# A layer of attention and FFN in one launch: x in four transfers, and new orders of every engine's work

### What is the reference?

```python
def reference(x, Wq, bq, Wk, bk, Wv, bv, gamma, beta, w_gate, w_up, w_down):   # x: 8 x 512 x 128
    x = x + attn(layernorm(x), Wq, bq, Wk, bk, Wv, bv, gamma, beta)
    x = x + ffn(layernorm(x), w_gate, w_up, w_down)
    return x

def attn(x, ...):                       # linear attention
    q = gelu(x @ Wq.T + bq) + 0.21
    k = gelu(x @ Wk.T + bk) + 0.21
    v = x @ Wv.T + bv
    z = 1.0 / (einsum('bhnd,bhd->bhn', q_heads, k_heads.mean(axis=2)) + 1e-6)
    kv = einsum('bhnd,bhne->bhde', rope(k) * n**-0.5, v * n**-0.5)
    res = einsum('bhnd,bhde->bhne', rope(q), kv) * z[..., None] + x
    return (res - mean(res)) / sqrt(var(res) + 1e-12) * gamma + beta

def quant(t):                           # per 16 values of the last axis
    scale = max(max(abs(t)) / 6.0, 1e-12)
    return nearest_of(0, 0.5, 1, 1.5, 2, 3, 4, 6)(abs(t / scale)) * sign(t) * scale

def ffn(x, w_gate, w_up, w_down):       # hidden size 352
    h = silu(quant(x) @ quant(w_gate).T) * (quant(x) @ quant(w_up).T)
    return quant(h) @ quant(w_down).T
```

### Which lines change?

x comes in four transfers of one tile (64 KB) and no longer in two of a pair (128 KB). SyncE issues tiles 0 and 2, ACT tiles 1 and 3, and DVE waits for both tiles of a pair. Beyond that no step is added or removed: each engine's list is put in a new order. The hunks that follow are the whole diff.

```diff
@@ -314,7 +314,8 @@
 
         @block.sync
         def _(sp):
-            sp.dma_start(pair(x_in, 0), pair(x_rows, 0)).then_inc(x_loaded[0], 16)
+            for j in range(PAIRS):
+                sp.dma_start(x_in[:, PAIR * j], x_rows[:, PAIR * j]).then_inc(x_loaded[j], 16)
             sp.dma_start(bias_rows[:, :], bias_rows_in).then_inc(bias_rows_loaded, 16)
             sp.dma_start(w_kv[:, :], w_kv_in).then_inc(w_kv_loaded, 16)
             sp.dma_start(pack[:, :], pack_in).then_inc(pack_loaded, 16)
@@ -332,7 +333,7 @@
         @block.vector
         def _(dve):
             def in_stats(j):
-                dve.wait_ge(x_loaded[j], 16)
+                dve.wait_ge(x_loaded[j], PAIR * 16)
                 for t in tiles_of(j):
                     nc.vector.bn_stats(stats[:, t, :], x_in[:, t, :]).then_inc(stats_done, 1)
                 for t in tiles_of(j):
@@ -517,40 +518,40 @@
             in_norm(1)
             rope_keys(0)
             weight_amax(GATE)
+            place_eps(0)
+            place_eps(1)
             weight_amax(UP)
-            place_eps(0)
             key_heads()
             rope_keys(1)
             weight_amax(DOWN)
             invert_denominators(0)
             weight_scales()
+            mask_heads()
             widen_z(0)
-            mask_heads()
+            place_eps(2)
             invert_denominators(1)
-            place_eps(1)
-            place_eps(2)
             widen_z(1)
             queries_over_den(0)
             even_queries(0)
             odd_queries(0)
             place_eps(3)
             queries_over_den(1)
+            odd_queries(1)
             even_queries(1)
-            odd_queries(1)
             times_gamma(0)
             times_gamma(1)
             weight_values(GATE)
             add_attention(0)
             add_attention(1)
+            x1_amax(0)
+            weight_values(UP)
+            x1_ratio(0)
             times_gamma(2)
-            x1_amax(0)
             times_gamma(3)
-            x1_ratio(0)
             add_attention(2)
             add_attention(3)
-            weight_values(UP)
+            x1_values(0)
             x1_amax(1)
-            x1_values(0)
             x1_ratio(1)
             weight_values(DOWN)
             hidden(0)
@@ -562,10 +563,10 @@
             hidden_inverse(1)
             hidden(2)
             hidden_amax(2)
+            hidden_inverse(2)
             hidden(3)
-            hidden_inverse(2)
+            hidden_values(0)
             hidden_amax(3)
-            hidden_values(0)
             hidden_inverse(3)
             hidden_values(1)
             hidden_ratio(3)
@@ -673,10 +674,10 @@
                 nc.gpsimd.memset(h_ratio[:, :, HIDDEN:], 0.0)
                 nc.gpsimd.memset(h_square[:, :, HIDDEN:], 0.0).then_inc(pads_set, 1)
 
+            make_head_mask()
+            set_power()
+            set_pads()
             make_identity()
-            set_pads()
-            set_power()
-            make_head_mask()
             make_centring()
             in_rstds(0)
             in_rstds(1)
@@ -685,25 +686,25 @@
             weight_below()
             weight_ratio(GATE)
             weight_ratio(UP)
+            weight_ratio(DOWN)
             add_beta()
-            weight_ratio(DOWN)
             res_rstds(0)
+            widen_x1(0)
             res_rstds(1)
-            widen_x1(0)
             x1_rstds(0)
             widen_x1(1)
+            x1_rstds(1)
             x1_means()
-            x1_rstds(1)
+            widen_hidden(0)
             hidden_below(0)
-            widen_hidden(0)
             pool_hidden_ratio(0, 1)
+            widen_hidden(1)
             hidden_below(1)
-            widen_hidden(1)
             pool_hidden_ratio(1, 2)
             widen_hidden(2)
             hidden_below(2)
+            pool_hidden_ratio(2, 3)
             widen_hidden(3)
-            pool_hidden_ratio(2, 3)
 
         @block.scalar
         def _(act):
@@ -817,7 +818,8 @@
                 nc.scalar.activation(table_probe[:, 1:2], power[:, 0:1], ACT.Silu)
 
             def start_loads():
-                act.dma_start(pair(x_in, 1), pair(x_rows, 1)).then_inc(x_loaded[1], 16)
+                for j in range(PAIRS):
+                    act.dma_start(x_in[:, PAIR * j + 1], x_rows[:, PAIR * j + 1]).then_inc(x_loaded[j], 16)
 
             def place_biases(j):
                 act.wait_ge(bias_rows_loaded, 16)
@@ -843,69 +845,69 @@
 
             start_loads()
             load_gelu()
+            lifts()
+            centre_input(0)
+            centre_input(1)
             place_biases(0)
             place_biases(1)
-            lifts()
+            centre_input(2)
             keep_xn(0)
             keep_xn(1)
+            centre_input(3)
             negative_sines()
             keys(0)
-            centre_input(0)
-            centre_input(1)
+            values(0)
+            values(1)
             keys(1)
-            values(0)
             queries(0)
-            values(1)
-            centre_input(2)
-            centre_input(3)
             queries(1)
             load_silu()
+            widen_weight(GATE)
             mean_of_beta()
+            widen_weight(UP)
             centre_beta()
-            widen_weight(GATE)
-            widen_weight(UP)
-            widen_weight(DOWN)
             keep_kv()
             weight_square(GATE)
+            widen_weight(DOWN)
+            weight_scale_t(GATE)
             weight_square(UP)
-            weight_scale_t(GATE)
             res_variance(0)
             res_variance(1)
             centre_gamma(0)
             centre_gamma(1)
+            weight_scale_t(UP)
+            weight_scale_t(DOWN)
+            weight_square(DOWN)
             res_variance(2)
             res_variance(3)
-            weight_scale_t(UP)
-            weight_scale_t(DOWN)
+            x1_scale_t(0)
+            x1_square(0)
             centre_gamma(2)
             centre_gamma(3)
             x1_variance(0)
             x1_variance(1)
-            x1_square(0)
-            weight_square(DOWN)
-            x1_scale_t(0)
             x1_variance(2)
             x1_variance(3)
-            x1_scale_t(1)
             silu_of(0)
             x1_square(1)
+            x1_scale_t(1)
             silu_of(1)
             silu_of(2)
+            hidden_square(0)
             place_x1(0)
+            hidden_scale_t(0)
             silu_of(3)
-            hidden_square(0)
-            place_x1(1)
-            hidden_scale_t(0)
-            place_x1(2)
             hidden_square(1)
             hidden_scale_t(1)
+            place_x1(1)
+            place_x1(2)
             hidden_scale_t(2)
             hidden_square(2)
             hidden_square(3)
             hidden_scale_t(3)
-            place_x1(3)
             outputs(0)
             outputs(1)
+            place_x1(3)
             outputs(2)
             outputs(3)
 
@@ -1113,65 +1115,65 @@
 
             mark_key_value_banks()
             keep_warm(WARM_UP)
+            open_denominators(0)
+            turn_xn(0)
             open_denominators(1)
-            turn_xn(0)
-            open_denominators(0)
             turn_xn(1)
             project_keys_values(0)
             project_keys_values(1)
             project_queries(0)
             sum_keys()
+            weight_floor(GATE)
             project_queries(1)
+            denominators(0)
+            keys_times_values(0)
+            weight_floor(UP)
+            keys_times_values(1)
             open_residual(0)
-            denominators(0)
-            weight_floor(GATE)
-            keys_times_values(0)
-            keys_times_values(1)
             denominators(1)
+            centre_kv()
             turn_z(0)
-            centre_kv()
+            weight_scale_turn(GATE)
+            turn_z(1)
             open_residual(1)
-            open_residual(2)
-            weight_floor(UP)
-            turn_z(1)
-            weight_scale_turn(GATE)
             attend(0)
             weight_grid(GATE)
+            weight_grid(UP)
+            weight_scale_turn(UP)
             open_residual(3)
+            weight_scale_turn(DOWN)
+            open_residual(2)
             attend(1)
-            weight_scale_turn(UP)
             weight_floor(DOWN)
-            weight_scale_turn(DOWN)
             x1_scale_turn(0)
-            weight_grid(UP)
             x1_floor(0)
+            weight_grid(DOWN)
             x1_grid(0)
-            weight_grid(DOWN)
-            x1_scale_turn(1)
             gate(0)
             up(0)
             gate(1)
+            x1_scale_turn(1)
             x1_floor(1)
             x1_grid(1)
             up(1)
             hidden_floor(0)
             gate(2)
             up(2)
+            hidden_scale_turn(0)
             gate(3)
+            hidden_scale_turn(1)
             up(3)
-            hidden_scale_turn(0)
+            hidden_floor(1)
             hidden_grid(0)
-            hidden_scale_turn(1)
-            hidden_floor(1)
```

(6 more changed lines are left out.)

### What does the profiler show before the change?

How to read it: one execution, slowest core, us unless ns; L and a number is a source line. 1 busy time by engine, 2 the same in 40 slices (tenths; PEclk the granted TensorE clock), 3 DMA queues, 4 the chain that set the end, 5 groups by cost and what they waited for, 6 DMA issues and landing times.

```text
span 39.0 us, 827 instructions; the slowest of 8 cores (37.1 to 39.0 us)
## 1 busy us (share of the span) xinstructions
PE 32.9 (84%) x235; PEld 25.8 (66%) x235; DVE 25.5 (65%) x85; ACT 26.4 (68%) x79; POOL 18.4 (47%) x47
## 2 busy tenths in 40 slices
PE   1999963999999989979991849999999999999600
PEld 1334443988898889479971649565664989899400
DVE  0600697500599998999999787769999958191000
ACT  0770295361999999998899995763279996852500
POOL 3786068000070729999728079800889993000000
PEclk9999999999999999999999999999999999999999
DMA  0069727999830000000000000000000000002231
GB/s 0 0 145 290 153 44 200 269 318 303 326 122 0 0 0 0 0 0 0 8 0 17 8 0 0 0 0 0 0 0 0 0 0 0 17 0 67 67 101 33
DMA packets 2548, 2.43 MB, mean 62 GB/s; under 512 B 240, under 2 KB 2416, under 8 KB 2544
## 3 DMA queue, kind: packets, MB, share of 16 engines
q1 hardware_dynamic: 2400, 2.25, 21.0%
q10 hardware_dynamic: 144, 0.13, 1.0%
HBM read 2.11 MB, written 0.26 MB: 61 GB/s over the span
## 4 chain that ended last, share of the span: by engine, by line
PE 50%; ACT 22%; DMA 9%; DVE 7%; POOL 3%; issue 2%
DMA x_in<-in_x 9%; PE bank L1110 7%; PE bank L1072 6%; PE bank L1028 6%; PE bank L1082 5%; PE bank L938 5%; PE bank L1019 4%; PE bank L1022 4%; PE bank L1020 4%; ACT L817 3%; ACT w_wide L736 3%; PE bank L930 3%; ACT x_less L769 3%; PE bank L1013 3%; ACT q_t L728 2%
## 5 line engine op out<-in xcount | busy, mean ns | idle before, releaser
L915 PE MATMUL bank<-const-bfloat16-1.0 128*128 128x512 bf16 x10 | 4.4, 629 | 0.8 <-PEq L1237 0.8
L628 POOL TENSOR_TENSOR k_turned<-k_rope 128x256 f32<-128x256 f32 x2 | 1.5, 726 | 5.4 <-DVE k_rope L367 5.4
L801 ACT ACTIVATE silu<-bank,x_rstd 128x352 f32<-128x352 f32 x4 | 2.2, 553 | 2.1 <-PE bank L1072 2.0
L915 PEld LDWEIGHTS bank<-const-bfloat16-1.0 128*128 128x128 bf16 x10 | 1.3, 141 | 3.0 <-issue 3.0
L367 DVE SCALAR_TENSOR_TENSOR k_rope<-k,rope 128x256 f32<-128x256 f32 x4 | 1.5, 420 | 2.8 <-ACT k L719 2.8
L1013 PE MATMUL bank<-floor_row,const-bfloat16-1.0 128*128 128x384 bf16 (+1 forms) x9 | 2.7, 315 | 0.7 <-DVE w_t L448 0.7
L1072 PE MATMUL bank<-w_t,xq_t 128*128 128x352 f32 x8 | 3.2, 476 | 0.0
L1110 PE MATMUL bank<-w_t,hq_t 128*128 128x128 f32 x24 | 3.1, 279 | 0.0
L504 DVE SCALAR_TENSOR_TENSOR hq_t<-bank,h_scale_t 128x384 f32<-128x384 f32 x4 | 2.2, 553 | 1.5 <-PE bank L1022 0.9
L1082 PE MATMUL bank<-w_t,xq_t 128*128 128x352 f32 x8 | 3.1, 466 | 0.0
L938 PE MATMUL bank<-w_kv,xn_t 128*128 128x256 f32 x8 | 2.9, 523 | 0.0
(11 more groups left out here) (136 smaller groups left out, 109.3 us busy)
## 6 DMA issues: line engine op xcount, KB each, us to landing
w_ffn<-in_w_ffn SPq DMA_DIRECT2D x3, 192.0 KB, 5.6
q_tables<-in_q_tables SPq DMA_DIRECT2D x1, 512.0 KB, 6.8
rope<-in_rope SPq DMA_DIRECT2D x1, 256.0 KB, 5.8
out<-y SPq DMA_DIRECT2D x4, 64.0 KB, 1.6
x_in<-in_x ACTq DMA_DIRECT2D x1, 128.0 KB, 3.6
x_in<-in_x SPq DMA_DIRECT2D x1, 128.0 KB, 3.4
bias_rows<-in_bias_rows SPq DMA_DIRECT2D x1, 128.0 KB, 3.3
w_kv<-in_w_kv SPq DMA_DIRECT2D x1, 128.0 KB, 4.2
```

What stands on the lines that cost most here:

```text
L915: return nc.tensor.matmul(to[:, :], nc.const_aps.tensor(1.0, [P, P], BF16), nc.const_aps.tensor(1.0, [P, 512], BF16), start=True, stop=True)
```

### How long did it take before?

| | before |
|---|---|
| median of 3 runs | 40.89 us (40.77 to 42.97) |
| the profiled execution | 40.88 us |
| its span, slowest core | 39.0 us (the cores: 37.1 to 39.0) |
| PE busy | 32.9 us, 84% |
| ACT busy | 26.4 us, 68% |
| DVE busy | 25.5 us, 65% |
| POOL busy | 18.4 us, 47% |
| chain that ended last | PE 50%, ACT 22%, DMA 9%, DVE 7%, POOL 3% |
| transfers of x, issue to landing | 3.4 and 3.6 us |

### What did the forecast say?

The prediction took TensorE to set the end from the first gate product on, so an earlier start there shortens the time. 0.9 + 0.1 + 0.1 = 1.1 us off 40.89 gave 39.8 us, between 39.0 and 40.9 us 8 times in 10.

### What happened to the run time?

The kernel now needs 2.7% less time.

The change made the kernel 2.7% faster: the ratio of after to before is 0.973, with a 95% interval of 0.968 to 0.978. The profiled execution took 39.93 us, against 40.88 us before. The ratio compares only the undisturbed runs of each kernel, and of the kernel after these are two of 20 (39.83 and 39.93 us); over all 20 runs of each the medians are 41.27 us after and 41.09 us before, so that the gain is not to be seen in them.

The account below looks back on a forecast made before the run.

Parts of the forecast that it names:

- The way to the first gate product: Chain to pair 0's quantized x1: values step at about 22.7 us in place of 23.57, 0.9 us earlier.
- Both detours: Before x1's values: GpSimd's pair 1 powers (0.69 us), TensorE's scale turn (0.44 us) before UP rounding (values 0.57 us); both leave.
- The rival: Attention's second product late, pair 1's x1 a microsecond late, TensorE waits mid-gate: 41.8 us; slower by over 2% 0.11.
- The front: Input stage: pair 0 lands perhaps 0.3 us earlier, place_biases and centre_input eat most; 0.1 to 0.2 us remain.
- the later loads: Part of the slower case, 41.8 us: later weight loads add to TensorE's wait in the middle of the gate products.
- The hidden stage: After the first gate product: TensorE hardly waits, so its new order is worth 0.1 us at most.

Follow-up runs that it names:

- the fastest kernel: The kernel after with x in two transfers of a pair and WARM_UP at 10 in place of 8: 39.63 us, ratio 0.962 to the kernel before.

### Why the time was right and most of its terms were not

**The total.** 39.8 us was predicted, the profiled execution took 39.93 us, and the ratio to before is 0.973, from 0.968 to 0.978. The gain of a microsecond did come, on the slowest core. But it came from somewhere else than the sum said, so the number was right by luck.

**The main cause.** Before the change, the slowest core of the profiled execution had its key and value projection at TensorE's lower level of 1.2 GHz: the products took 0.44 us each, and 0.22 us once the engine had risen at about 9.7 us. Its first keys were evicted at 9.73 us; the other cores had them at 7.68 to 8.57 us. 0.93 us of its 39.0 us span were lost there, and the span after the change is 38.0 us with no such core. Two things show it. The kernel before with WARM_UP at ten in place of eight and nothing else changed took 39.95 us, against 41.44 us for the kernel before on the same chip; that alone is the level of the changed kernel. And of 18 further runs of the unchanged kernel before, 17 had at least one core with a span of 39.0 us or more; the one that had none took 39.73 us, less than the 39.83 and 39.93 us of the only two runs of the changed kernel in which no core was slowed. Like compared with like, no saving is to be seen. The prediction took TensorE's rate in this stretch for given; the slow stretch stood in the profile (a mean of 523 ns for these products of 256 columns on the slowest core, with single ones at 379) and was not read.

Whether the change itself makes such cores rarer is only weakly shown. In the 20 runs of the changed kernel 33 of 160 cores had a span over 38.5 us; in the 18 further runs of the kernel before it was 52 of 144. On the slowest core the statistics of x start at 3.75 us in place of 4.25 us, and TensorE stands idle for 0.64 us ahead of its first transpose in place of 0.95 us. Yet over 20 runs the medians of the two kernels are the same within half a per cent (41.27 and 41.09 us), and single cores of 38.6 to 39.2 us with a mean granted clock of 1.000 appear in other runs of the changed kernel too. One slowed core of eight is enough to set the time, and 18 of the 20 runs had one. So the 2.7% are the rate of TensorE on the slowest core, which the change may only have met more luckily, and not work saved.

**The way to the first gate product, predicted 0.9 us shorter.** The right mechanism, mis-sized by half: from the first key eviction to the first gate product it is 0.48 us shorter, 13.84 against 14.32 us, as means over the cores at full rate. Both detours did go: the powers of pair 1 ahead of pair 0's scales, and UP's values ahead of x1's bank. One reading was wrong: the first gate product was said to wait for x1's values, but before the change these were out at 23.99 us and TensorE was still busy with the DOWN rounding and the turn of pair 1's scales until 24.26 us, where the gate product stands in the chain that ended last. The path led through TensorE's own list, and the values step had some slack. And what the UP rounding does to those behind it was not priced. Attention's second pair starts at 19.45 us on the slowest core, the turn of pair 0's scales stands behind it at 20.51 us, and then ScalarE has pair 0's scales and squares and the centred gammas of pair 1 in a row (0.38, 0.19 and 0.69 us of the chain) before VectorE may add pair 1's attention and get to x1's values. The rival, that the second attention product comes late and TensorE waits in the gate products, did not come true: TensorE is busy 5.00 of 5.00 us behind the first gate product.

**The front, predicted 0.1 to 0.2 us better.** Wrong in sign. On the cores at full rate the first keys are evicted 0.37 us later (8.55 against 8.18 us). x lands earlier: its statistics start at 3.34 in place of 3.56 us on average, but SyncE issues one transfer more, about 0.43 us, ahead of the bias rows and the rope table, and those are what ScalarE waits for. On core 0 the biases are placed from 5.73 us in the changed kernel, and from 4.42 us before; these rows of ScalarE's timeline are of the changed kernel:

```profile
5.73 1.11 ACT L827 COPY bank<-bias_rows 128x512 f32<-128x512 f32 x2 [1.13 <-DMA bias_rows<-in_bias_rows]
...
8.57 0.42 ACT L733 ACTIVATE rope<-rope 128x256 f32<-128x256 f32 x1 [0.57 <-DMA rope<-in_rope]
8.89 0.37 ACT L720 ACTIVATE k<-bank 128x256 f32<-128x256 f32 x1
```

and these of the kernel before:

```profile
4.42 1.11 ACT L825 COPY bank<-bias_rows 128x512 f32<-128x512 f32 x2 [1.71 <-DMA bias_rows<-in_bias_rows]
...
8.25 0.42 ACT L732 ACTIVATE rope<-rope 128x256 f32<-128x256 f32 x1 [0.59 <-DMA rope<-in_rope]
8.57 0.37 ACT L719 ACTIVATE k<-bank 128x256 f32<-128x256 f32 x1
```

The first keys start as soon as the rope table has landed and is negated, in both. Over the cores at full rate that negation starts 0.38 us later after the change (8.16 against 7.77 us). The prediction named the later loads as a risk and left them out of the sum. The Trainium skill, "DMA: Bandwidth & Descriptors", section "Issuing engines are not separate DMA queues", says that transfers started from several engines share the same 16 DMA engines and only save the time to issue them. Of that the traces show the time to issue: each of SyncE's first five issues takes 0.39 to 0.43 us, and one more of them ahead of the rope table is about what that table comes later. Whether the transfers also slowed each other was not taken apart. In sum, x in four pieces won 0.22 us at the input and lost more at the rope table. Two comparisons bear it out. With the new orders and WARM_UP at ten, the first keys of the profiled execution are evicted at 8.68 us on average with x in four pieces and at 8.32 us with x in pairs. And with the old orders and x in four pieces, the two cores at full rate had them at 8.80 and 8.98 us, against 8.18 us with x in pairs.

**The hidden stage, predicted at most 0.1 us better.** Wrong in sign as well, for the stretch as a whole: from the first gate product to the last eviction it is 12.81 us against 12.63 us. TensorE sets this stretch: on the slowest core it is idle in it for 0.12 us before and for 0.03 us after. So the tenth of a microsecond of waiting did go, as forecast. But the turn of pair 1's scales, 0.22 us in the chain, was moved from ahead of the first gate product to behind it. Work that moves across the point where the binding engine begins to be full is not saved.

**The sum for a core at full rate** is thus -0.48 + 0.18 + 0.37 = +0.07 us, against a forecast of -1.1 us: the last evictions begin at 35.21 us after and 35.13 us before.

### What carries over to other kernels?

Before anything is summed up, look at the spans of all cores, and ask why the slowest is slow: where one core stands 1.3 us above seven others, the time is set by what befell that core, and a shorter dataflow on the others is not seen. In each early stage, take the time from the start of one matmul to the start of the next, for products of the same data type and number of columns. Two values a factor of two apart (0.44 and 0.22 us here) mean that TensorE was not at its upper level all through. A few more unread products ahead of the stage are then the cheapest thing to try: here they freed all 32 cores of four runs in the kernel before, but two of four runs of the kernel after still had a slow core. And where such a slowed core sets the time in most runs, compare the spans of the undisturbed cores before a gain is credited to the change. When a transfer is split, count what is issued behind it on the same queue, and which engine's list waits for that first.

### What did the runs show of the hardware?

The granted clock of the profile was 1.00 on the slow core before, all through the stretch in which its products took 0.44 us for 256 columns. The column doesn't show that the engine had not yet risen, but it does show a later fall: 0.50 from 8 to 11 us on core 5 with the four transfers alone, whose eight products took 3.59 us, 0.45 us each.

The moment of the rise differs from core to core of one execution, with the same instructions. In the kernel before, the ten unread products of 512 columns at the start (two that open the banks, eight of the warm-up) took 3.69 us on core 3, where the shortest has a duration of 380 ns, and 4.42 us on core 2, where none is under 586 ns. The idle time behind the warm-up doesn't decide alone: with the new orders and x in pairs, core 1 stood idle for 1.46 us and then had the projection in 3.36 us; with two more warm-up products a core stood idle for 1.38 us and had it in 1.90 us. The Trainium skill, "TensorE: Matmul & The Clock Gate", section "What's actually happening", says that the gate watches activity on a free-running schedule that doesn't reset when a kernel starts; the spread over the cores agrees with that. Whether the longer warm-up helps by closing the gap or by being active longer ahead of it was not taken apart, and why 2 of 7 runs of the fastest kernel took 42.19 and 42.41 us was not profiled; both stay open.
